# An embedding tower's start: where all ids are cast and stored, when the weights are loaded, and a new order of steps

## The edit

ScalarE's cast of the ids of all groups (`ids_half`), which the store to `hot_ids_16` waits for, stands behind the copy of the first group's ids and no longer behind that of the second. Of the loads that ScalarE issued together behind the second group's ids (three pieces of W, w1, the biases, w3, w2) only the first piece of W stays there; the second and third follow the copies of the first two looked-up groups of chunk 0 into e_t, and the layers' weights and biases the third. `ORDER` is written anew: the same 830 letters' worth of steps in another sequence. Ahead of the first g stand 27 p, 22 h, 25 o or O (before: 29, 25, 28); the second i stands at place 9 (before: 25), the first t behind 548 matmul slots of TensorE's list (before: 408, counted 8 for a g, r, 1 or 2 and 12 for an h).

```diff
--- before.py
+++ after.py
@@ -156,14 +156,14 @@
 
 
 ORDER = """
-ppipppopohoppoohhOppohoppihppohooOophoophohphhhpopopohhopphOphhooopppophhohhhphohohpghOpoohhpOrohphghhoothrOho
-ohghtOhhoghhgrOgorOrghorhghhgtOOorhrgOOrhgrOgrgrghrgrhOghrgOrOgrgOthrOghrgrgOOhhgrOhgtrrghrghOgoOrrgOhrghhghrO
-grOgrtrgrOhghhOgrroghrghorgrOhOgrghhgrrogrhghrgrOOOhghrghrghorg1o11g1rr1tg1rgr1gtO1r1g11gt111rghrgOrOhgrrohohO
-grOhohghrghrgohrhg1rg11gt1rOg1Org1rgor1ghrhgOrhgOoOrhgtrOhrgrhthgOhrghrghrg11g1rgrrgr1gOr1g1Orgtr1gr2g22gr2gOr
-r2gO22g2rgthrgrorhOghrghhgrhgrhgOrrOghrg3r3Og11grrg11tgr1gO1rg1rrg11g1trgOrrg1Orgrt1g11ghOhrogOrhgrhgrOhgrhOgh
-rgrhhogrrghrg1trgr1g1rg11g1rg1rgr1grrg11tgrrg11gr1g1rgr2tgr2gr2grrg2rgr2g2rg2grg2rg1rg1rgr1gr1gr1gr1tgrrg1rgr1
-t1gtr1g1rg11grrg1rg1rg1trgr1g1rg1rg11gr1g1rg1trg1rgrrg11grrgr1g33trg2r2g22gr2gr2gr2grrgr2tg1rg11grrg1rg11g1rgr
-rgrt1gr1g11gr1g3rgrg3rgr1gr1gr1grgrr11111r111111112222222233
+ppipopppippphooOophhopohoppophOppohhoopphohohhpppohpoOhhooohophophophhhphOhpghopohhhophOorhhpophoohohopOghhooO
+hgorhhhgrOgrOgOhtOrghhgrohgtrrOhghhgorOrghrgOrgOrghhogrhOtrghOrghhtghrOorgrhOgOOhhogrOrgrgrgrgOhhghrOgOrhgOhtr
+grrgrgOrgrghhghrtgOrrgOhhgOhrgorrgOhrgrgOrghhgOrrghorOghrOhghrOg1rtOgr1g1rgr1g11g1rg1rg1rrg1tOr1g11gr1trgrOhgh
+rghrOhogOrohghhrghrghOhrgrt1gr11ogtOo11g1O1rOgrhghrgrhghrOgOhroohghhrtOgrrhgrhgO11gr1g1rgrrg11g1rgr2g2Otrgr2gO
+rOt2grrg2rgr2g22grOhgrhghrghrghOrgrhOgrOrgrhghrg11gOrtrg11gtr1grrg11gr1grOO1gtO1rgrrg11g1rgr1OghohOrgthrghhrgh
+rghrOgrOhghrogrrhg11grt1rg1rg1rg1rg1rg3r3g1t1g1r1gr1gr11gr2g2rgr2g2rgr2g2rtgrrg22gr3gr3g1rg1rg1rgr1grrtg1rg11g
+1rg1rgtrrg11gr1g1rgrrgrt1g1rg11gr1gr1gr1gr1grtrg1r1g1rg1rg11g1rg2t2g2rrrg2rg22g2rgrrg2rg11g1rtgrrgrg1grg1rgrrg
+t1rg11grrg11g1rg1rg3rgr3gr1gr1gr1gr1r1111r111111112222222233
 """
 
 START = [(0, 0), (1, 0), (0, 1), (0, 2), (1, 1), (0, 3), (1, 2), (2, 0), (1, 3), (2, 1), (2, 2), (3, 0), (2, 3), (3, 1),
@@ -571,16 +571,11 @@
                     h = step[1]
                     act.wait_ge(ids_spread, h + 1)
                     nc.scalar.copy(hot_sb[:, h, PER // 2:PER, :], t_ps[:, PER // 2:PER, :]).then_inc(ids_high, 1)
-                    if h == HOT_RING - 1:
+                    if h == 0:
                         act.wait_ge(hot_ids_raw, 16)
                         nc.scalar.copy(ids_half[:, :], ids_raw[:, :]).then_inc(ids_halved, 1)
-                        for n in range(1, len(W_PIECES)):
-                            load_w(act, n)
-                        act.dma_start(w1_sb[:, :, :], w1_lay).then_inc(consts, 16)
-                        act.dma_start(b1_sb[:, :], b1).then_inc(consts, 16)
-                        act.dma_start(b2_sb[:, :], b2).then_inc(consts, 16)
-                        act.dma_start(w3_sb[:, :], w3).then_inc(consts, 16)
-                        act.dma_start(w2_sb[:, :, :], w2.rearrange("(m p) n -> p m n", p=P)).then_inc(consts, 16)
+                    if h == HOT_RING - 1:
+                        load_w(act, 1)
                 elif kind == "one_hot" and step[4]:
                     _, _, h, n, _ = step
                     number = one_hot_no[step[1:4]]
@@ -600,6 +595,15 @@
                     c = step[2]
                     wait_for_place(act, k, c)
                     nc.scalar.copy(e_t[:, e_slot(k, c), :], bank_of(use)).then_inc(x_taken, 1)
+
+                    if k == 0 and c + 2 < len(W_PIECES):
+                        load_w(act, c + 2)
+                    elif k == 0 and c == len(W_PIECES) - 2:
+                        act.dma_start(w1_sb[:, :, :], w1_lay).then_inc(consts, 16)
+                        act.dma_start(b1_sb[:, :], b1).then_inc(consts, 16)
+                        act.dma_start(b2_sb[:, :], b2).then_inc(consts, 16)
+                        act.dma_start(w3_sb[:, :], w3).then_inc(consts, 16)
+                        act.dma_start(w2_sb[:, :, :], w2.rearrange("(m p) n -> p m n", p=P)).then_inc(consts, 16)
                 elif kind == "layer1" and ends:
                     m = step[2]
                     if k == 0 and m == 0:
```

## The computation

```python
# ids (2048, 40); 40 tables of 1000 to 125000 rows x 32; W (780, 32, 32); dense_ctx (2048, 16)
e = stack([tbl_f[ids[:, f]] for f in range(40)], axis=1)          # (2048, 40, 32)
z = einsum('bke,kef,bkf->bk', e[:, I], W, e[:, J])                # 780 pairs of fields
h = concatenate([z, dense_ctx], axis=1)                           # (2048, 796)
h = maximum(h @ W_top1 + b_top1, 0)                               # 512 wide
h = maximum(h @ W_top2 + b_top2, 0)                               # 256 wide
y = h @ W_top3                                                    # (2048, 1)
```

## The kernel as it stood

| | |
|---|---|
| time, median of 3 | 1160.81 us (1157.28 to 1166.34) |
| the profiled execution's own time | 1166.48 us |
| its span | 1164.7 us |
| TensorE matmul | 891.3 us busy, 77%, 7176 instructions |
| VectorE | 527.7 us, 45% |
| ScalarE | 280.2 us, 24% |
| GpSimd | 425.2 us, 37% |
| DMA | 38.12 MB, mean 33 GB/s |
| mean granted TensorE clock | 0.805 |
| chain that ended last | PE 67%, issue 15%, another core or an unknown queue 12%, ACT 3% |

### Its profile

One profiled execution on the slowest core, in us unless ns is written; L12 is line 12 of the kernel. 1 busy time (PEld: TensorE's weight loads), 2 busy tenths in 40 slices (PEclk: granted clock), 3 DMA queues, 4 the chain that ended last, 5 costly groups with the idle time before them and its releaser, 6 DMA issues.

```text
span 1164.7 us, 16550 instructions
## 1 busy us (share of the span) xinstructions
PE 891.3 (77%) x7176; PEld 202.2 (17%) x7176; DVE 527.7 (45%) x495; ACT 280.2 (24%) x214; POOL 425.2 (37%) x452
## 2 busy tenths in 40 slices
PE   4222383858878977998669879738898898899998
PEld 1000030112111211222112112101211121122222
DVE  3000190437353933374136437324553373388883
ACT  3000181345443701344211333204000000000001
POOL 6777217152435055522723252453315505500000
PEclk8555595669778978697669779878977899899999
DMA  3050021020202020010201002110100101111010
GB/s 127 13 210 13 5 82 34 14 55 6 53 7 55 17 59 10 19 50 7 57 6 33 6 11 50 31 24 7 34 4 10 37 20 19 28 38 28 2 30 1
DMA packets 30089, 38.12 MB, mean 33 GB/s; under 512 B 11232, under 2 KB 19312, under 8 KB 29760
## 3 DMA queue, kind: packets, MB, share of 16 engines
q1 hardware_dynamic: 13968, 24.29, 7.2%
q0 software_dynamic: 14336, 7.37, 4.2%
q10 hardware_dynamic: 1712, 5.41, 1.2%
HBM read 21.22 MB, written 0.07 MB: 18 GB/s over the span
## 4 chain that ended last, share of the span: by engine, by line
PE 67%; issue 15%; another core or an unknown queue 12%; ACT 3%; DVE 1%; ACTq 0%; DMA 0%; SPq 0%; DVEq 0%
PE t_ps L811 27%; PE z_ps L835 19%; PE x_ps L854 10%; PE x_ps L775 7%; PE x_ps L867 2%; ACT one_hot L593 2%; ACT one_hot L596 1%; PE t_ps L854 1%; PE t_ps L775 1%; PE t_ps L867 1%; DVE prod L696 0%; ACT tables L569 0%; DMA prod<-idx_lay 0%; PE x_ps L879 0%
## 5 line engine op out<-in xcount | busy, mean ns | idle before, releaser
L696 DVE TENSOR_TENSOR prod<-t_ps,e_t 128x1024 f32<-128x1024 f32 x392 | 460.6, 1214 | 479.1 <-remote 318.1
L544 POOL DMA_INDIRECT rows<-cold_tables,idx x448 | 425.0, 949 | 587.1 <-DVE e_t L703 452.5
L811 PE MATMUL t_ps<-e_t,w_sb 32*64 32x512 f32 x3120 | 353.7, 660 | 54.1 <-issue 46.9
L835 PE MATMUL z_ps<-prod,select 128*32 128x512 f32 x1560 | 261.4, 654 | 54.6 <-issue 35.4
L593 ACT ACTIVATE one_hot<-hot_sb,row_number 128x2048 bf16<-128x2048 f16 (+1 forms) x61 | 116.7, 1913 | 239.2 <-remote 156.4
L854 PE MATMUL x_ps<-z_sb,w_sb 128*32 128x512 f32 x800 | 137.6, 631 | 15.2 <-issue 13.8
L775 PE MATMUL x_ps<-one_hot,tables 128*32 128x512 bf16 x1074 | 98.9, 408 | 40.7 <-issue 35.0
L811 PEld LDWEIGHTS t_ps<-e_t,w_sb 32*64 32x64 f32 x3120 | 73.7, 138 | 305.6 <-issue 212.4
L775 PE MATMUL t_ps<-one_hot,tables 128*32 128x512 bf16 x198 | 46.0, 533 | 96.9 <-issue 90.2
L596 ACT ACTIVATE one_hot<-one_hot 128x2048 bf16<-128x2048 bf16 (+1 forms) x61 | 111.4, 1827 | 1.9
L674 DVE TENSOR_SCALAR one_hot<-hot_sb,row_number 128x2048 bf16<-128x2048 f16 (+1 forms) x51 | 35.9, 727 | 121.0 <-remote 116.6
(11 more groups left out here) (29 smaller groups left out, 69.5 us busy)
## 6 DMA issues: line engine op xcount, KB each, us to landing
e_t<-e_t SPq DMA_DIRECT2D x64, 128.0 KB
rows<-cold_tables,idx POOLq DMA_INDIRECT x448
e_t<-e_t SPq DMA_DIRECT2D x112, 64.0 KB
hot_sb<-hot_ids SPq DMA_DIRECT2D x10, 512.0 KB
w_sb<-w_lay ACTq DMA_DIRECT2D x1, 1792.0 KB
z_sb<-hot_tables SPq DMA_DIRECT2D x4, 320.0 KB, 5.7
w_sb<-w_lay ACTq DMA_DIRECT2D x1, 1152.0 KB
w_sb<-w_lay ACTq DMA_DIRECT2D x1, 896.0 KB
```

Of the source, the lines that this page charges most:

```text
L544: pool.indirect_dma_start(out=rows[:, slot, span, :], out_offset=None, in_=table, in_offset=bass.IndirectOffsetOnAxis(ap=idx[:, n, span:sp ...
L696: nc.vector.tensor_tensor(prod[:, u % PROD_SLOTS, 0:banks, :], t_ps[:, at:at + banks, :], by, ALU.mult).then_inc(mult_done, 1)
L811: mm = nc.tensor.matmul(t_ps[cols, at + n, :], w_sb[part, b, cols], e_t[part, e_slot(k, of[side]), :], start=True, stop=True)
L835: mm = nc.tensor.matmul(z_ps[E * q:E * q + E, :], select[:, E - PER - PER * s:2 * E - PER - PER * s], prod[:, (u + q // 2) % PROD_SLOTS, q ...
```

## Forecast, written ahead of the run

The prediction took TensorE's supply of instructions while GpSimd issues gathers to bound the kernel. Its terms, 0 for the first stretch, -2 splits, -4 turns and +3 weights, summed to -3 us: 1158 us, range 1134 to 1181.

## Timing with the edit

About level: a run takes 0.38% more time than it did.

| | before | after |
|---|---|---|
| time, median of 35 | 1165.78 us | 1170.30 us (1163.22 to 1175.12) |
| ratio to before | | 1.0038, 95% interval 1.0025 to 1.0051 |
| profiled execution, its span | 1166.48 us, 1164.7 us | 1167.0 us, 1165.2 us |
| TensorE matmul busy | 891.3 us | 862.3 us |
| GpSimd busy | 425.2 us | 425.6 us |

The change makes the kernel slower by 0.4%, some 4.5 us. The two profiled executions lie only 0.5 us apart (the one after was 3.3 us quicker than its median), so the traces are read for where time went and came from, and the medians for the sum.

A forecast was written before the change was run, and what follows sets the result against it.

The forecast's parts named there:

- the gathers starve TensorE: While GpSimd issues gathers TensorE lacks instructions: 13 matmuls from 29 to 58 us, 366 from 145 to 174 us.
- the first stretch stays as it is: First 96 gathers run to about 125 us, TensorE crawls until about 136 us; earlier casts and ids bring 0 us.
- moving the weights costs about 3 us: Weight loads leave the idle stretch for the dense one, whose queues are in use; about 5 MB, mostly hidden: +3 us.
- more table splits ahead of the look-ups save 2 us in the dense stretch: Slightly more splits precede each look-up, perhaps 2 of 0.8 us off the dense stretch, where VectorE is busy: -2 us.
- close pairs of turns go from seven to six, worth -4 us: First turn 140 matmul slots later; one close pair fewer saves a quick run-in of some 6 us: -4 us.
- The forecast that most would cancel: Whole kernel: terms sum to -3 us; chance 0.44 within 1%, 0.32 faster and 0.24 slower by over 1%.

The follow-up runs named there:

- old order, paired against apart: The kernel before with its first 22 turns two by two, against it with eleven turns moved so joined runs part: 1197.90 us against 1168.73 us on one chip.

## Review

### Why the prediction was right and wrong

Here "lost" is time beyond what the matmuls take in dense stretches at full clock, 618 us in all; a run is an unbroken row of gathers, which GpSimd issues at 1.24 us each; a turn is the step of VectorE that frees a slot for 16 more of them; a "crawl" is a stretch in and behind a run in which TensorE starts few instructions, down to one load or matmul in 1.4 us; the old order is `ORDER` as before, the new one that of the change.

**The main cause.** The new order pushes more gathers together, and this gave back what it gained: with its gathers apart it took 0.988 and 0.986 of the time of the kernel before on two chips, as it stands 1.004. Five pairs of turns fall so close in it that their gathers form one unbroken run of 32, in the old order two pairs (GpSimd waits for a turn 17 times after, 20 before). With nothing but turns moved apart, the changed kernel took 1150.3 us and not 1170.3; with all of the first 22 in pairs, 1191.0 us. That is 4 us for each of its five joined runs. Three more than before, at 2.7 us (old order, paired against apart) to 4 us, are 8 to 12 us lost, against a measured loss of 4.5 us. All this acts on the edges of a large sum: 547 us are lost both before and after, and most of that is made by the gathers, of which the change removes none. With only 22 instead of 352 gathers behind the first 96 the kernel took 751.0 us, where the kernel before took 1147.3 us beside it.

**That the gathers starve TensorE: right, and now shown for all but the first run.** The prediction had it from coincidence. In the first run TensorE starts one load or matmul every 1.4 us; in a later run it is quick for some 4 us, then falls off (29 matmuls in 2 us, then 5), and comes to 3 in 8 us if the run lasts 40 us. That the crawl comes from TensorE's own list is ruled out: with few gathers the same instructions keep it busy for 150.00 us between 350 and 500 us. The first run was kept in every kernel; its crawl looks the same.

**That the first stretch stays as it is: right.** TensorE does 10 matmuls from 58 to 87 us before and after, whatever was cast or spread earlier. The lost time to the end of the first run is 118.9 and 117.4 us.

**That moving the weights costs about 3 us: not resolved, small.** The new loads alone, with the old order, gave ratio 1.0029 (1.0001 to 1.0058), but beside the new order the old loads were slower than the new ones (1.0056 and 1.0038).

**That more table splits ahead of the look-ups save 2 us in the dense stretch: the direction is right.** From the end of the first run to the next gather the old order took 44.3 us for 347 matmuls, the new one 49.7 us for 478; some 22 us of this were lost before and 17 us after. Whether the splits did it isn't separated.

**That close pairs of turns go from seven to six, worth -4 us: this step failed, and with it the sign.** The pairs were counted by the matmul slots between them, not by what decides: whether the second turn comes before the 20 us of gathers of the first are out. (Counted as gaps of at most 76 slots the list has seven and six, and one of the seven ends in a turn that frees no slot for gathers.) In the new order the pairs 40 to 68 slots apart joined and the one 76 apart did not; in the old order two pairs, 56 and 64 slots apart, joined, and two others 56 apart did not, since slots aren't equal in time. The count of joined runs rose from two to five. The price was off too. A joining saves a second edge: it loses 2.7 us less in the quick first 8 us and 2.2 us less behind, and 8.5 us more in the crawl, 4.0 us in all by the traces, 6 us in the prediction.

**That the rest of the new order counts for nothing: the prediction has no term for it, and that was too little.** With 23 runs of gathers in both orders and on one chip the new order took 1150.0 us against 1168.7 us. Most of this lies behind the crawls: 14 us less is lost in the 8 us behind the runs, and 8 us less in between and in the tail. Why TensorE returns sooner in the new order stays open. So does why parting the old order's two joined runs gave nothing (1168.7 against 1168.0 us) where two joinings at 2.7 us had to give 5: twelve turns were moved for it, and one of the moves may cost what the parting gave. That joined runs cost time and that the rest of the new order is better on this chip are each shown; that they add up to the measured 4.5 us is not.

**The sum.** 1158 us was forecast, 1170.3 measured, where the kernel before rose from 1160.8 of three runs to 1165.8 of 35. As a change, -3 us was forecast, within 1% of no change, and +4.5 us came. The forecast that most would cancel held, but in part by luck: two terms that it had wrong, three more joined runs (8 to 12 us) and the better rest of the order, cancelled each other.

### What to carry to other kernels

When one engine stands still with "issue" while GpSimd issues gathers, count the unbroken runs of gathers from GpSimd's waits before anything else, and spread the steps that free their slots at least one run apart: here that alone took 20 us off the changed kernel, while the new places of the loads were worth under 4 us either way. It gave the old order nothing, so it has to be measured. An order of steps has to be judged by where these runs end up, in time and not in letters. No order tried here took off more than some 20 us; the large sum, near 400 us, went only when the gathers did.

### What the runs showed of the hardware

- During a run of indirect DMAs from GpSimd, TensorE issues at nearly full rate for some 4 us (60 matmuls from 240 to 244 us and 29 in the next 2 us, with the first gather at 242 us) and then falls (5 in the next 2 us), down to one instruction in about 1.4 us. ScalarE doesn't show this: in the trace before, ScalarE was busy 6.02 of 8 us from 240 to 248 us, inside a run.
- What holds TensorE's issue isn't seen in any trace, but DMA traffic at that moment is ruled out: TensorE still crawled from 128.1 to 136 us of the trace before, when no packet moved. The Trainium skill, Runtime: NRT & Kernel Launch, "Instruction fetch mechanics", says that an engine fetches its instructions by DMA in blocks ahead of their use, and that this is mostly hidden. The traces agree: no packet of instructions moved from 71 to 136 us, so this crawl is not a wait for one.
- The crawl outlasts the gathers, and the longer the run the more: from the last gather to the first 2 us with ten matmuls, a median of 2.1 to 2.9 us behind 16 gathers and 5.0 to 5.2 us behind 32, and about 12 us behind 96 (the kernels before and after, and the new order apart and paired).
- In a crawl the granted clock is 0.50 (1.2 GHz), and it comes back only once TensorE has run densely again: 0.50 from 280 to 288 us with 9 matmuls, 0.92 in the next 8 us with 89. The Trainium skill, TensorE: Matmul & The Clock Gate, "HAM oscillation — how this bites in real kernels", has stretches of work start at the low clock behind each long wait. The traces agree, here with the wait made by gathers.
- The same kernel differs by chip: with its turns apart the old order had a span of 1141.2 us at a mean granted clock of 0.810 on one and 1166.9 us at 0.804 on another, with the same 23 runs of gathers.
